# Four buffers in place of two for each f16 half of the softmax weights, in a two-layer cross-attention kernel

### What does this kernel compute?

```python
# layer 0
xn, fn = layernorm(x, gamma_x, beta_x), layernorm(xf, gamma_f, beta_f)
q, k, v = xn @ Wq, fn @ Wk, fn @ Wv                  # split into 16 heads
w = softmax(q k^T / sqrt(32))                        # over the 77 context rows
x = x + w v
# layer 1: input is the x that layer 0 made
Q, K, V = x @ Wq.T + bq, ctx @ Wk.T + bk, ctx @ Wv.T + bv
x = layernorm(softmax(Q K^T / sqrt(32)) V @ Wo.T + bo + x) * ln_gamma + ln_beta
```

### What does the change do?

`parts` gets four buffers for each half (TURNS) in place of two. Unit u uses buffer u % TURNS, so the writer of a half waits for the turn of unit u-4 where it waited for that of unit u-2. The turns, their order on the queue, `prob` with its two buffers and `probT` with its four stay as they are.

```diff
-        parts = [[sb(f"part{i}{s}", [P, UP], F16) for s in range(2)] for i in range(2)]
+        parts = [[sb(f"part{i}{s}", [P, UP], F16) for s in range(TURNS)] for i in range(2)]
...
-                sp.dma_start_transpose(probT[HI][u % TURNS][:], parts[HI][u % 2][:])\
+                sp.dma_start_transpose(probT[HI][u % TURNS][:], parts[HI][u % TURNS][:])\
                   .then_inc(s_turned[HI][u % TURNS], 16)
                 sp.wait_ge(s_plow, n)
-                sp.dma_start_transpose(probT[LO][u % TURNS][:], parts[LO][u % 2][:])\
+                sp.dma_start_transpose(probT[LO][u % TURNS][:], parts[LO][u % TURNS][:])\
                   .then_inc(s_turned[LO][u % TURNS], 16)
...
-                for s in range(2):
+                for s in range(TURNS):
                     pool.memset(parts[i][s][:, UK:UP], 0.0).then_inc(s_clear, 1)
...
                 pool.wait_ge(s_exp, n)
-                before = turns(layer, b, u - 2)
+                before = turns(layer, b, u) - 1
                 if not is_int(before, 0):
-                    pool.wait_ge(s_turned[LO][(u - 2) % TURNS], before * 16)
-                pool.tensor_tensor(by_heads(parts[LO][u % 2][:, 0:UK]), by_rows(prob[u % 2]),
-                                   by_heads(parts[HI][u % 2][:, 0:UK]), ALU.subtract).then_inc(s_plow, 1)
+                    pool.wait_ge(s_turned[LO][u % TURNS], before * 16)
+                pool.tensor_tensor(by_heads(parts[LO][u % TURNS][:, 0:UK]), by_rows(prob[u % 2]),
+                                   by_heads(parts[HI][u % TURNS][:, 0:UK]), ALU.subtract).then_inc(s_plow, 1)
...
-                before = turns(layer, b, u - 2)
+                before = turns(layer, b, u) - 1
                 if not is_int(before, 0):
-                    act.wait_ge(s_turned[HI][(u - 2) % TURNS], before * 16)
+                    act.wait_ge(s_turned[HI][u % TURNS], before * 16)
                 act.wait_ge(s_sub, n)
-                act.activation(by_heads(parts[HI][u % 2][:, 0:UK]), by_rows(p), ACT.Exp).then_inc(s_phigh, 1)
+                act.activation(by_heads(parts[HI][u % TURNS][:, 0:UK]), by_rows(p), ACT.Exp).then_inc(s_phigh, 1)
```

### What did one profiled run look like?

One profiled execution on the slowest core, in us unless ns is written; L12 is line 12 of the kernel. 1 busy time (PEld: TensorE's weight loads), 2 busy tenths in 40 slices (PEclk: granted clock), 3 DMA queues, 4 the chain that ended last, 5 costly groups with the idle time before them and its releaser, 6 DMA issues.

```text
span 1153.3 us, 29559 instructions
## 1 busy us (share of the span) xinstructions
PE 1022.4 (89%) x10256; PEld 808.7 (70%) x10256; DVE 902.1 (78%) x1860; ACT 633.3 (55%) x991; POOL 722.8 (63%) x977
## 2 busy tenths in 40 slices
PE   5974989999889998999889998999889999998875
PEld 4763767777677776777767776777677777776664
DVE  5855678888778887888878887888868888888675
ACT  3434456556555655556556555566555656565542
POOL 4204354776747685776757685776748586767754
PEclk9976999999999999999999999999989999999997
DMA  7536476685758676585857677585767686665533
GB/s 265 188 106 149 104 148 129 119 165 109 172 83 158 123 164 128 114 164 108 168 91 157 121 165 133 112 160 106 176 83 159 122 163 140 118 130 101 109 82 83
DMA packets 394417, 154.95 MB, mean 134 GB/s; under 512 B 362733, under 2 KB 363245, under 8 KB 394273
## 3 DMA queue, kind: packets, MB, share of 16 engines
q1 hardware_dynamic: 394273, 153.02, 64.6%
HBM read 29.69 MB, written 21.32 MB: 44 GB/s over the span
## 4 chain that ended last, share of the span: by engine, by line
PE 63%; DVE 12%; issue 8%; DMA 6%; ACT 5%; POOL 3%; SPq 3%; DVEq 0%; ACTq 0%; POOLq 0%
PE misc L678 31%; PE misc L789 14%; PE heads_out L829 8%; PE scores L811 6%; DMA probT<-part 5%; PE misc L775 3%; DVE prob L1160 3%; DVE top L1152 2%; DVE xT L1132 1%; DMA xin<-xnew 1%; ACT xT L935 1%; DVE zc L1122 1%; DVE stat L1137 1%; ACT prob L953 1%; DVE cT L1132 1%
## 5 line engine op out<-in xcount | busy, mean ns | idle before, releaser
L596 POOL TENSOR_TENSOR part<-prob,part 128x616 f16<-128x616 f32 x256 | 337.1, 1317 | 324.4 <-ACT prob L953 317.2
L678 PE MATMUL misc<-xT,w_q 128*128 128x512 f32 x1536 | 405.7, 411 | 4.8 <-DVE xT L1132 4.8
L678 PEld LDWEIGHTS misc<-xT,w_q 128*128 128x128 f32 x1536 | 283.0, 192 | 75.3 <-DVE xT L1132 5.6
L952 ACT ACTIVATE part<-prob 128x616 f16<-128x616 f32 x256 | 182.8, 714 | 203.7 <-DVE prob L1160 148.4
L829 PEld LDWEIGHTS heads_out<-v_now,probT 128*128 128x128 f16 x3840 | 158.6, 99 | 120.0 <-issue 67.9
L829 PE MATMUL heads_out<-v_now,probT 128*128 128x66 f16 (+1 forms) x3840 | 188.3, 202 | 58.3 <-DMA probT<-part 27.6
L789 PE MATMUL misc<-w_o,cT 128*128 128x512 f32 x768 | 210.4, 415 | 20.7 <-DVE xT L1132 11.0
L1160 DVE TENSOR_TENSOR prob<-scores,top 128x616 f32<-128x616 f32 x256 | 203.6, 795 | 11.2 <-POOL part L596 3.4
L1152 DVE TENSOR_REDUCE top<-scores 128x8 f32<-128x616 f32 x256 | 202.2, 790 | 12.0 <-issue 11.5
L933 ACT ACTIVATE q_all<-misc,cols 128x512 f16<-128x512 f32 x128 | 88.0, 687 | 208.8 <-PE misc L678 208.8
L953 ACT ACTIVATE prob<-prob 128x616 f32<-128x616 f32 x256 | 180.1, 704 | 0.0
(11 more groups left out here) (89 smaller groups left out, 915.9 us busy)
## 6 DMA issues: line engine op xcount, KB each, us to landing
xnew<-x SPq DMA_DIRECT2D x64, 256.0 KB, 3.0
xin<-xnew SPq DMA_DIRECT2D x64, 256.0 KB, 2.6
result<-zc SPq DMA_DIRECT2D x64, 256.0 KB, 3.1
probT<-part SPq DMA_TRANSPOSE x512, 2.7
value_images<-v_now SPq DMA_DIRECT2D x2, 1584.0 KB, 7.9
v_now<-value_images SPq DMA_DIRECT2D x8, 396.0 KB, 3.7
x<-w_turned SPq DMA_DIRECT2D x3, 1024.0 KB, 6.4
k_now<-k_all SPq DMA_DIRECT2D x32, 38.5 KB, 2.2
```

Of the source, the lines that this page charges most:

```text
L596: pool.tensor_tensor(by_heads(parts[LO][u % 2][:, 0:UK]), by_rows(prob[u % 2]), by_heads(parts[HI][u % 2][:, 0:UK]), ALU.subtract).then_in ...
L678: mm = pe.matmul(dst, w[a][:, k, g * P:(g + 1) * P], act[b][:, k, :], start=(n == 0), stop=(n == 3 * KC - 1))
L952: act.activation(by_heads(parts[HI][u % 2][:, 0:UK]), by_rows(p), ACT.Exp).then_inc(s_phigh, 1)
```

### What were the times without the change?

| what | value |
|---|---|
| time, median of 3 executions (range) | 1153.14 us (1151.5 to 1154.19) |
| profiled execution: time / span of the trace | 1155.06 / 1153.3 us |
| TensorE matmuls busy | 1022.4 us (89%) |
| VectorE busy | 902.1 us (78%) |
| GpSimd busy | 722.8 us (63%) |
| ScalarE busy | 633.3 us (55%) |
| turning DMAs (`probT<-part`) | 512, median 2.7 us from issue to landing |
| chain that ended last | PE 63%, DVE 12%, issue 8%, DMA 6%, ACT 5%, SPq 3%, POOL 3% |

### What was expected?

The prediction took TensorE, busy for 89% of the span, as the path, with most ScalarE waits off it. 25 waits at some 0.25 us each make 6 us: 1153 - 6 = 1147 us, range 1139 to 1153.5 us.

### What happened to the run time?

Change in run time: -0.57%.

| | before | after |
|---|---|---|
| time, median of 16 executions of each | 1154.81 us | 1148.41 us |
| lowest to highest | 1151.5 to 1159.43 us | 1141.87 to 1155.5 us |
| ratio, 95% interval | | 0.9943 [0.9923, 0.9964] |

The change makes the kernel faster by 0.57%, some 6.4 us. The profiled execution of the kernel after took 1155.5 us, the slowest of its 16. So its span says little; its waits say where the time went. One of the nine executions of the last kernel of the experiments took 1288.42 us at a granted clock of 0.738, where the other eight had 0.913 to 0.969; this slow one is left out of its ratio.

What follows compares the result with a forecast made beforehand.

Steps and rivals of the forecast that it cites:

- Faster, 1147 us, within 1139 to 1153.5 us: Whole kernel: 1147 us forecast; chances 0.62 for faster by over 0.2%, 0.25 for within 0.2%, 0.13 for slower.
- What pays is not the turn but the split of the transposed context behind the exponentials: At 574 to 578 us: the turn gains almost nothing; the late split reaches the path, up to 1.7 of 4.30 us.
- TensorE's own waits for the turned data stay, and the first long wait gives nothing: TensorE's 27.6 us of waits for turns stay; ScalarE's 12.0 us wait, with a 13.2 us twin on TensorE, is given nothing.
- The price: At 573 to 578 us: ScalarE's late split idled VectorE 1.74 us, TensorE's 2.85 us followed; up to 1.7 us reach the path.
- 25 waits that can go, each worth 0.25 us, 6 us in all: ScalarE before the high half: 42.7 us in 25 waits, 1.7 us each; about one seventh reaches TensorE, making 6 us.
- the other sum, ten waits at 1.7 us each for 17 us: If all of the VectorE idle came back at 10 of the waits: 17 us won, time 1136 us.
- The rival: Earlier exponentials put ScalarE and GpSimd work ahead of TensorE's splits: 0.25 us lost at 25 places, 1159 us; slower had 0.13.

Runs made afterwards that it cites:

- the last kernel of the experiments: The kernel after, with ScalarE's old wait for the turn of the unit two before put back at every unit but unit 5 of layer 1: ratio 0.9963 [0.994, 0.9986].

### Why was the prediction right in its time and wrong in its place?

The main cause: before, ScalarE waited for a turning DMA ahead of the exponentials of unit 5 of layer 1 in most blocks, and the split of the transposed context that the next output projection needs stood behind that wait in ScalarE's order. With four buffers that wait is gone, and TensorE waits 3.4 us in all for this split where it waited 9.6 us. Ahead of that unit ScalarE had waited in 10 of the 16 blocks, 13.7 of its 54.7 us, and these are the ten blocks in which TensorE then waited 0.57 us or more for the split. With the old wait put back at this one unit in sixteen alone the kernel was back at the time of before (ratio 1.0006 [0.9983, 1.003]); with it put back at all other units and not at this one it kept the ratio of 0.9963 [0.994, 0.9986].

- Faster, 1147 us, within 1139 to 1153.5 us: right. The medians are 1154.81 us before and 1148.41 us after, 6.4 us less where 6 us were forecast.
- What pays is not the turn but the split of the transposed context behind the exponentials, since ScalarE works in order: right. At the unit that pays, the high half lay ready 1.1 to 2.8 us before its turn started on the queue, in all 16 blocks of the kernel before; and with four buffers for the high half alone TensorE waited longer for turned data, 30.1 us for 27.6 us, while its waits for the split fell to 3.2 us and the kernel had a ratio of 0.9969 [0.9949, 0.999].
- TensorE's own waits for the turned data stay, and the first long wait gives nothing: right, nearly. TensorE's waits went from 27.6 to 24.3 us, the long one from 13.2 to 13.1 us.
- The price was read from one stretch, 573 to 586 us of the kernel before, behind a wait of ScalarE of 4.30 us: VectorE's idle of 1.74 us and TensorE's stop of 2.85 us were taken to follow from it and to be on the path. This step failed. In the kernel after, TensorE's stop at that place was 2.54 us; only its releaser changed, from VectorE to "issue", at the end of a loop pass. Over the three loop passes that reload the values in such a place, the 8 units with the load (timed from VectorE's subtraction of the first unit to that of the ninth) took 98.28 us before (33.56 + 33.04 + 31.68) and 94.38 us after (31.06 + 32.71 + 30.61), but the 8 units behind them, with the loop end, took 108.86 us before (36.00 + 35.07 + 37.79) and 111.50 us after (37.59 + 36.08 + 37.83): of 3.9 us won, 2.6 us were given back. These are single traces, and the stops at a loop end are between 2.4 and 4.1 us in the two, so the split into won and given back is rough. But with the old wait at all units but unit 5 of layer 1 ScalarE still stood 4.97, 4.77 and 5.62 us there, and the same 16 units of the three passes took 205.33 us, against 205.88 us in the kernel after and 207.14 us before. So what these longest waits cost does not show.
- 25 waits that can go, each worth 0.25 us, 6 us in all: the product was near by luck, its terms were not. The gain sits at the output projection behind that split: in the kernel before TensorE waited for the split 0.57 to 0.83 us in 10 of the 16 blocks, 7.5 us in all, of which 1.5 us are left in the kernel after: ten places at some 0.6 us, not 25 at 0.25 us. The waits of the other six, 0.25 to 0.48 us, hardly changed (2.2 us before, 1.9 us after). TensorE waited 0.83 us at most, so the other sum, ten waits at 1.7 us each for 17 us, was out of reach there.
- The rival, that exponentials made earlier get ahead of the splits and the time ends at 1159 us, did not come about: TensorE's waits for the split of the transposed context fell, and those of the output projection's line for the other split stayed at 11.0 us.
- Not foreseen: with four buffers for the high half alone, GpSimd took over 29.6 us of waits for the turns of the low half (2.8 us before), and the kernel still had a ratio of 0.9969 [0.9949, 0.999]. So waits of GpSimd cost nothing that could be measured.

Open: the high half alone and the kernel after lie at 0.9969 and 0.9943, in different series and with intervals that overlap. In the series of the high half alone, the kernel after with a hold on the queue that held nothing back had 0.9963 [0.9939, 0.9986], so there is no sign that the low half adds something once the high half is free; a small share is not ruled out. Alone it added nothing (1.0007 [0.9987, 1.0026]).

### What carries over to other kernels?

A wait of an engine that works in order is priced by the instruction that stands behind it and by who asks for that next, not by its length: here 17.7 us of waits at the one place cost the whole gain and 60.1 us elsewhere cost nothing that could be measured. So look in the timeline for the engine on the path, find what it waited for, and follow that back through the other engine's order to the wait in front of it; here more buffers ahead of that instruction were enough, and the high half of the pair held the gain as far as could be measured.

### What did the runs show of the hardware?

The same kernel's time differs from one execution to the next, and TensorE's clock with it. The 16 executions of the kernel after had a mean granted clock of 0.961 to 0.973 and spans from 1140.1 us (at 0.970) to 1153.8 us (at 0.961). The profiled one shows where it happens. TensorE's timeline from 108 to 120 us, the kernel before:

```profile
111.41 0.73 PE L829 MATMUL heads_out<-v_now,probT 128*128 128x66 f16 x15 [0.59 <-DVE x L1178]
113.55 3.04 PE L678 MATMUL misc<-xT,w_q 128*128 128x512 f32 x12 [1.41 <-DVE xT L1132]
```

and the kernel after:

```profile
111.49 0.73 PE L829 MATMUL heads_out<-v_now,probT 128*128 128x66 f16 x15 [0.59 <-DVE x L1178]
113.63 5.46 PE L678 MATMUL misc<-xT,w_q 128*128 128x512 f32 x12 [1.41 <-DVE xT L1132]
```

The idle times ahead are the same, 0.59 and 1.41 us, and yet the 12 matmuls took 3.04 us in the one and 5.46 us in the other: the granted clock from 112 to 124 us was 1.00 before and 0.72 after, a part of the stretch at the lower of its two levels (1.2 GHz) and the rest at the upper (2.4 GHz). The Trainium skill, "TensorE: Matmul & The Clock Gate", section "What's actually happening", says that the throttled clock is the default and activity releases it. The trace agrees in so far as the clock fell after a row of idle times of 0.58 to 1.41 us, but in one execution and not in the other. A straight line through the 16 spans over their clocks falls by 0.9 us for each 0.001; at a clock of 0.965 it gives a span of 1149.3 us, and such a line through 35 executions of the kernel before, from the later series, 1154.8 us. So at an equal clock the two are some 5.5 us apart, by this estimate. The line is no rule: one execution each of the two kernels with the old wait at some units had a mean clock of 0.920 and 0.913, and their spans were 1150.2 and 1155.2 us, not the 40 us longer that the line would give.

In the kernel after, each end of a loop pass stops TensorE for some microseconds that no engine explains. Two of the five in its timeline:

```profile
455.60 0.58 PE L811 MATMUL scores<-k_now,q_all 64*128 64x154 f16 x12 [2.68 <-issue]
...
586.66 0.74 PE L811 MATMUL scores<-k_now,q_all 64*128 64x154 f16 x12 [2.54 <-issue]
```

The Trainium skill, "Runtime: NRT & Kernel Launch", section "Instruction fetch mechanics", says that a taken branch to a page of code outside those already fetched stalls until that page is fetched. The trace agrees in so far as the five stops, 16.1 us in all, come once for each jump back, 128 to 131 us apart; that it is the fetch, no run here shows.
